# Blank rows of the experts' slots written by two indirect DMAs of GpSimd instead of eight register-addressed DMAs of SyncE

### What does this kernel compute?

```python
h = _layernorm(x, axis=-1) * (1 + ca) + sa
x = x + ga * _L0_attn_ref(h, L0_attn_Wq, L0_attn_bq, L0_attn_Wk, L0_attn_bk, L0_attn_Wv, L0_attn_bv)
h = _layernorm(x, axis=-1) * (1 + cb) + sb
x = x + gb * _L0_ffn_ref(h, L0_ffn_w_router, L0_ffn_w1, L0_ffn_b1, L0_ffn_w2, L0_ffn_b2)
# _L0_ffn_ref:
probs = jax.nn.softmax(logits, axis=-1)
topk_w, topk_idx = jax.lax.top_k(probs, TOP_K)
h = jax.nn.gelu(jnp.einsum('te,ieh->tih', xf, w1) + b1)
out = jnp.einsum('tih,ihe->tie', h, w2) + b2
out = jnp.sum(out * weights[..., None], axis=1)
```

### What does the change do?

The 8 unused tiles get fixed rows behind all regions (`slots` grows by 8 x 128 rows), which SyncE fills early. The 128 rows behind each expert's last one are written by two indirect DMAs of GpSimd: one writes one row from each of the 128 partitions (16 for each expert), the other one run of `BLANK_ROWS` = 8 rows from each. The source of the second is a tile of blank rows in the space of `h_hi` and `h_lo`, which SyncE fills. VectorE computes both index columns, and the tile codes get one more step that leads to the unused tiles.

```diff
+BLANK_ROWS = P * E // P
-BLANKS = 10
+BLANKS = 12
...
+        blank_rows = h_parts[:].rearrange("p a b -> p (a b)")[:, 0:BLANK_ROWS * ROW].bitcast(F32)
...
-        slots_dram = nc.dram_tensor("slots", (NSLOT, ROW), F32, kind="Internal").ap()
+        slots_dram = nc.dram_tensor("slots", (NSLOT + UNUSED * P, ROW), F32, kind="Internal").ap()
+        slot_runs = slots_dram.rearrange("(n j) r -> n (j r)", j=BLANK_ROWS)
@@ SyncE
+            sp.wait_ge(s("blank_ready"), 1)
+            sp.dma_start(slots_dram[NSLOT:].rearrange("(t p) r -> p t r", p=P),
+                         blank[:].rearrange("p (o r) -> p o r", o=1).to_broadcast([P, UNUSED, ROW])).then_inc(s("blank_tiles"), 16)
             sp.wait_ge(s("w1_joined"), 1)
...
                 if t == FULL:
                     sp.wait_ge(s("route_tiles"), 2)
-                    sp.wait_ge(s("blanks_written"), 16 * E)
+                    sp.wait_ge(s("blank_tiles"), 16)
+                    sp.wait_ge(s("blanks_written"), 32)
                     sp.wait_ge(s("placed_last"), 16 * TOPK * (NT - PLACED))
...
-            def write_blanks():
-
-                sp.wait_ge(s("blank_ready"), 1)
-                sp.wait_ge(s("route_blanks"), 1)
-                for e in range(E):
-                    n = 1 if e < E - 1 else UNUSED
-                    row = sp.value_load(blank_i[0:1, e:e + 1], min_val=0, max_val=NSLOT - n * P)
-                    sp.dma_start(slots_dram[bass.ds(row, n * P)].rearrange("(t p) r -> p t r", p=P),
-                                 blank[:].rearrange("p (o r) -> p o r", o=1).to_broadcast([P, n, ROW])).then_inc(s("blanks_written"), 16)
-
+            sp.wait_ge(s("m_filled"), NTH[("P", B - 1, 5)] + 1)
+            sp.dma_start(blank_rows.rearrange("p (n r) -> p n r", r=ROW),
+                         blank[:].rearrange("p (o r) -> p o r", o=1).to_broadcast([P, BLANK_ROWS, ROW])).then_inc(s("blank_filled"), 16)
...
-                if what == "tile" and n == BLANKS:
-                    write_blanks()
@@ GpSimd
+                    if n == BLANKS:
+                        pool.wait_ge(s("blank_filled"), 16)
+                        pool.wait_ge(s("route_blanks"), 1)
+                        nc.gpsimd.indirect_dma_start(
+                            out=slots_dram, out_offset=bass.IndirectOffsetOnAxis(ap=blank_i[:, 0:1], axis=0),
+                            in_=blank[:], in_offset=None).then_inc(s("blanks_written"), 16)
+                    if n == BLANKS + 1:
+                        pool.wait_ge(s("blanks_written"), 16)
+                        nc.gpsimd.indirect_dma_start(
+                            out=slot_runs, out_offset=bass.IndirectOffsetOnAxis(ap=blank_i[:, 1:2], axis=0),
+                            in_=blank_rows, in_offset=None).then_inc(s("blanks_written"), 16)
                     now = min(sent + 2, n)
@@ VectorE
-                            nc.vector.tensor_copy(blank_i[:], next_e[:, u]).then_inc(s("route_blanks"), 1)
+                            link(nc.vector.tensor_tensor(blank_t[:], next_e[:, u], blank_sel[:], ALU.mult))
+                            link(nc.vector.tensor_reduce(blank_f[:, 2:3], blank_t[:], AX.X, ALU.add))
+                            nc.vector.tensor_tensor(blank_f[:, 0:1], blank_f[:, 2:3], blank_j[:], ALU.add)
+                            link(nc.vector.tensor_scalar(blank_f[:, 1:2], blank_f[:, 2:3], 1.0 / BLANK_ROWS, 0.5 - 0.5 / BLANK_ROWS, ALU.mult, ALU.add))
+                            link(nc.vector.tensor_scalar(blank_f[:, 1:2], blank_f[:, 1:2], BIG, None, ALU.add))
+                            link(nc.vector.scalar_tensor_tensor(blank_f[:, 1:2], blank_f[:, 1:2], -BIG, blank_j[:], ALU.add, ALU.add))
+                            nc.vector.tensor_copy(blank_i[:], blank_f[:, 0:2]).then_inc(s("route_blanks"), 1)
```

More of the change, by code:

```diff
@@ L260, in build @@
         h_f = sb("h_f", [P, 2, GQ * P])
-        h_hi = sb("h_hi", [P, SEQ], F32R)
-        h_lo = sb("h_lo", [P, SEQ], F32R)
+        h_parts = sb("h_parts", [P, 2, SEQ], F32R)
+        h_hi, h_lo = h_parts[:, 0], h_parts[:, 1]
         qk = sb("qk", [P, 2, 4, SEQ], F32R)
@@ L294, in build @@
         count = sb("count", [P, E])
-        blank_i = sb("blank_i", [P, E], I32)
+        blank_at = sb("blank_at", [P, E])
+        blank_sel = sb("blank_sel", [P, E])
+        blank_t = sb("blank_t", [P, E])
+        blank_j = sb("blank_j", [P, 1])
+        blank_f = sb("blank_f", [P, 3])
+        blank_i = sb("blank_i", [P, 2], I32)
         upto_n = sb("upto_n", [P, LEVELS + 1, E])
@@ L298, in build @@
         end_t = sb("end_t", [P, 1 + LEVELS * E])
-        shift = sb("shift", [P, LEVELS, E])
+        shift = sb("shift", [P, LEVELS * E + 1])
         step = sb("step", [P, LEVELS * E])
@@ L350, in build @@
             "choice_made weight_sub weight_exp route_slots route_blanks diag_ready route_tiles blank_ready "
-            "blanks_written placed_first placed_last x_in_0 x_in_1 x_in_2 x_in_3 x_in_4 x_in_5 x_in_6 x_in_7 x_in_8 "
+            "blank_filled blank_tiles blanks_written placed_first placed_last x_in_0 x_in_1 x_in_2 x_in_3 x_in_4 x_in_5 x_in_6 x_in_7 x_in_8 "
             "xT_mm xT_ready hid_mm tile_weights gelu_ready "
@@ L417, in load_row @@
             def load_row(t):
-                return sp.value_load(row_i[0:1, t:t + 1], min_val=0, max_val=NSLOT - P)
+                return sp.value_load(row_i[0:1, t:t + 1], min_val=0, max_val=NSLOT + (UNUSED - 1) * P)
             def load_w1(t):
@@ L531, in _ @@
             nc.gpsimd.iota(iota_p[:], [[FULL, 2]], base=0, channel_multiplier=1, **f)
+            nc.gpsimd.iota(blank_at[:], [[-P // E, E]], base=0, channel_multiplier=1, **f)
             nc.gpsimd.iota(first_e[:], [[REGION, E]], base=0, channel_multiplier=0, **f)
@@ L538, in _ @@
             nc.gpsimd.iota(h2[:, :, D:D + 1], [[TOPK * P, NT], [1, 1]], base=0, channel_multiplier=TOPK, **f)
+            link(nc.gpsimd.memset(blank_sel[:], 1.0))
+            n = P // E
+            link(nc.gpsimd.affine_select(out=blank_sel[:], in_=blank_sel[:], compare_op=ALU.is_ge, fill=0.0, base=0,
+                                         pattern=[[-n, E]], channel_multiplier=1))
+            link(nc.gpsimd.affine_select(out=blank_sel[:], in_=blank_sel[:], compare_op=ALU.is_ge, fill=0.0, base=n - 1,
+                                         pattern=[[n, E]], channel_multiplier=-1))
             link(nc.gpsimd.memset(blank[:], 0.0))
@@ L949, in tile_steps @@
                 J = levels * E
-                end, dif = end_t[:, 0:1 + J], step[:, 0:J - 1]
+                end = end_t[:, 0:1 + J]
                 link(nc.vector.tensor_tensor(n_tiles[:, 0:levels], upto_n[:, 1:levels + 1], upto_n[:, 0:levels], ALU.subtract))
@@ L953, in tile_steps @@
                                                   0.0, ALU.mult, ALU.add))
[L954 to L957, removed]
+                nc.vector.tensor_tensor(shift[:, 0:J].rearrange("p (l e) -> p l e", e=E), upto_n[:, 0:levels],
+                                        end[:, 0:J].rearrange("p (l e) -> p l e", e=E), ALU.subtract)
+                link(nc.vector.tensor_scalar(shift[:, J:J + 1], end[:, J:J + 1], -1.0, BIG + E * REGION_TILES, ALU.mult, ALU.add))
+                link(nc.vector.tensor_tensor(step[:, 0:J], shift[:, 1:J + 1], shift[:, 0:J], ALU.subtract))
             def tile_codes(stage, levels):
                 J = levels * E
-                end, dif = end_t[:, 0:1 + J], step[:, 0:J - 1]
+                end, dif = end_t[:, 0:1 + J], step[:, 0:J]
                 me = iota_p[:, stage:stage + 1]
-                link(nc.vector.scalar_tensor_tensor(code_j[:, 0:J - 1], end[:, 1:J], me, dif, ALU.is_le, ALU.mult))
-                link(nc.vector.tensor_reduce(code[:], code_j[:, 0:J - 1], AX.X, ALU.add))
+                link(nc.vector.scalar_tensor_tensor(code_j[:, 0:J], end[:, 1:], me, dif, ALU.is_le, ALU.mult))
+                link(nc.vector.tensor_reduce(code[:], code_j[:, 0:J], AX.X, ALU.add))
                 link(nc.vector.tensor_tensor(code[:], code[:], me, ALU.add))
@@ L1052, in attend @@
                 if i == BIAS_STEP:
+                    link(nc.vector.tensor_tensor(blank_t[:], blank_at[:], blank_sel[:], ALU.mult))
+                    nc.vector.tensor_reduce(blank_j[:], blank_t[:], AX.X, ALU.add)
                     dve.wait_ge(s("bias_loaded"), 32)
```

### What did one profiled run look like?

The page is one execution under the profiler, slowest core; times in us unless marked ns, Lnnn a source line. Parts: engine busy times, 40 slices in busy tenths (PEclk is TensorE's granted clock), DMA queues, the critical chain, the costliest instruction groups (busy, mean ns, idle before and its releaser), DMA issues.

```text
span 346.0 us, 8781 instructions
## 1 busy us (share of the span) xinstructions
PE 318.3 (92%) x2494; PEld 299.0 (86%) x2494; DVE 247.8 (72%) x903; ACT 195.9 (57%) x517; POOL 179.4 (52%) x192
## 2 busy tenths in 40 slices
PE   7899999999998989999999999859999999999970
PEld 6757899978988779999999998859999999999960
DVE  5988898997887977899868567414444445889754
ACT  2456644466434375345557656516767677887850
POOL 5023004142028657167763647777798777455560
PEclk9999999999999999999999999969999999999995
DMA  7499000004201001015540656462212336665523
GB/s 197 123 295 255 2 0 3 0 3 161 85 1 34 31 0 56 11 39 155 168 104 16 174 141 181 128 152 79 83 41 71 96 87 207 194 191 155 171 82 115
DMA packets 40654, 35.34 MB, mean 102 GB/s; under 512 B 9264, under 2 KB 33072, under 8 KB 40608
## 3 DMA queue, kind: packets, MB, share of 16 engines
q1 hardware_dynamic: 35232, 25.60, 26.9%
q0 software_dynamic: 4320, 8.92, 7.6%
q10 hardware_dynamic: 1056, 0.26, 0.3%
HBM read 20.64 MB, written 14.12 MB: 100 GB/s over the span
## 4 chain that ended last, share of the span: by engine, by line
PE 64%; DVE 20%; issue 4%; DMA 4%; POOL 2%; SPq 2%; ACT 1%; DVEq 0%; POOLq 0%
PE ps_s L1323 16%; PE ps_t L1340 15%; PE ps_o L1250 10%; PE ps_t L1264 5%; PE ps_s L1158 3%; PE ps_s L1160 3%; PE ps_s L1159 3%; DVE nmax L992 2%; PE ps_s L1307 2%; DVE h_f L815 2%; DMA xs<-slots 2%; DVE h L762 2%; PE ps_m L1211 1%; POOL slots L579 1%; SPq L471 1%
## 5 line engine op out<-in xcount | busy, mean ns | idle before, releaser
L602 POOL DMA_INDIRECT pairs<-pT,dst_i x71 | 69.7, 982 | 34.8 <-DVE pT L1094 21.8
L579 POOL DMA_INDIRECT slots<-h,slot_i x64 | 62.3, 974 | 34.3 <-issue 17.9
L710 ACT ACTIVATE probs<-ps_s,w_t 128x128 f32<-128x128 f32 x220 | 62.7, 368 | 28.8 <-DVE w_t L1064 16.8
L1340 PE MATMUL ps_t<-w_sb,probs 128*128 x568 | 76.2, 278 | 1.2 <-DVE pT L1094 0.7
L1340 PEld LDWEIGHTS ps_t<-w_sb,probs 128*128 128x128 f32 x568 | 70.0, 194 | 1.7 <-issue 1.6
L1250 PE MATMUL ps_o<-v_sb,pT 128*128 128x128 f32 x512 | 62.6, 276 | 1.5 <-DVE x_sb L860 0.9
L1250 PEld LDWEIGHTS ps_o<-v_sb,pT 128*128 128x128 f32 x512 | 60.5, 192 | 3.9 <-DVE x_sb L860 1.7
L1323 PE MATMUL ps_s<-xT,w_t 128*128 128x128 f32 x440 | 59.8, 280 | 0.0
L1323 PEld LDWEIGHTS ps_s<-xT,w_t 128*128 128x128 f32 x440 | 55.2, 197 | 0.0
L674 ACT ACTIVATE probs<-ps_s,nmax 128x1024 f32<-128x1024 f32 x32 | 35.6, 1112 | 34.6 <-DVE nmax L992 33.2
L1094 DVE TENSOR_TENSOR pT<-ps_t,b_bc 128x128 f32<-128x128 f32 x71 | 20.7, 291 | 47.8 <-PE ps_t L1340 40.0
(11 more groups left out here) (182 smaller groups left out, 468.1 us busy)
## 6 DMA issues: line engine op xcount, KB each, us to landing
xs<-slots SPq DMA_DIRECT2D x71, 65.0 KB, 2.6
qk<-w_biased SPq DMA_DIRECT2D x16, 258.0 KB, 3.3
pT<-pairs SPq DMA_DIRECT2D x7, 512.0 KB, 4.3
w_biased<-w_sb SPq DMA_DIRECT2D x1, 2064.0 KB, 7.1
w_sb<-in_L_ffn_w_dram SPq DMA_DIRECT2D x1, 2048.0 KB, 14.3
out_dram<-x_sb SPq DMA_DIRECT2D x7, 256.0 KB
x_sb<-in_L_attn_x_dram SPq DMA_DIRECT2D x3, 512.0 KB, 3.8
pairs<-pT,dst_i POOLq DMA_INDIRECT x71, 3.2
```

The costliest lines, as they stand in the source:

```text
L579: nc.gpsimd.indirect_dma_start(out=slots_dram, out_offset=bass.IndirectOffsetOnAxis(ap=slot_i[:, k, first + t:first + t + 1], axis=0), in_ ...
L602: nc.gpsimd.indirect_dma_start(out=y_dram, out_offset=bass.IndirectOffsetOnAxis(ap=dst_i[:, u, 0:1], axis=0), in_=y_sb[:, u], in_offset=No ...
L710: ins = nc.scalar.activation(gT[:, t % 2, j * P:(j + 1) * P], ps_h(t)[:, j * P:(j + 1) * P], ACT.Gelu_apprx_tanh, bias=w1_of(t)[:, HID + j ...
L1340: ins = nc.tensor.matmul(ps_y(t - 1), gT[:, (t - 1) % 2, j * P:(j + 1) * P], w[:, bass.ds(at + j * D, D)], start=(j == 0), stop=(j == HB - 1))
```

### What were the times without the change?

| | before |
|---|---|
| time, median of 3 runs | 346.25 us |
| the profiled execution: its own time / its span | 347.96 us / 346.0 us |
| TensorE matmul busy | 318.3 us (92%) |
| VectorE busy | 247.8 us (72%) |
| ScalarE busy | 195.9 us (57%) |
| GpSimd busy | 179.4 us (52%) |
| mean granted TensorE clock | 0.977 |
| share of TensorE in the chain that ended last | 64% |
| `pairs` sends of GpSimd (L602) | 71 of 0.98 us |
| `slots` scatters of GpSimd (L579) | 64 of 0.97 us |
| `pT<-pairs` reads of SyncE (L457), 512 KB | 4.3 us from issue to landing |

### Did it help?

The edit cost 1.1% of the run time.

| | before | after |
|---|---|---|
| time, median of 4 runs | 346.24 us (345.76 to 346.33) | 350.38 us (348.77 to 351.44) |
| ratio of the times | | 1.0107, 95% interval 1.0061 to 1.0152 |
| the profiled execution: its own time / its span | 347.96 / 346.0 us | 350.37 / 348.6 us |

The change made the kernel slower by 4.1 us by the medians (1.2%), by 1.1% in the ratio of the table. The two traces differ by less, 2.6 us by their spans: the profiled execution of before took 1.7 us more than its median, that of after just its median.

The account below looks back on a forecast made before the run. It took the experts' token tiles as bound by the supply of xs, with SyncE's gain lost at GpSimd's queue. 346.25 + 0.4 (later wait end) + 2 (clock) = 348.6 us; it predicted 348.5 us, range 345.2 to 350.8 us.

Parts of the forecast that it names:

- The gain of SyncE: At the experts' token tiles, taking the blank stores off SyncE gives TensorE up to 5.4 + 2.7 = 8.1 us.
- The loss to VectorE: The new small operations of VectorE take back perhaps 0.5 us of TensorE's gain at the token tiles.
- The shift of GpSimd: Two more indirect DMAs in GpSimd's queue put every result send 2.5 us later, plus an estimated 0.5 us.
- The extra 0.5 us for the size of the second DMA: In GpSimd's queue, the second blank DMA is eight times as large, so an estimated 0.5 us was added.
- That the read was released by the 39th send before the change: The send starting at 281.15 us is the last that the first reading back of pairs, issued at 284.29 us, waits for.
- the prediction's own slack: At the first reading back of pairs: landing at 288.6 us, ScalarE's use at 290.69 us, so 2.1 us of slack.
- The wait: At the first reading back, TensorE's gain turns into about 8 us of waiting, ending about 0.4 us later than before.
- The clock: Behind the wait at the first reading back, an idle stretch that long should lower the clock again, costing about 2 us.
- the sum of the prediction: At the first reading back, 0.4 us of later wait end and 2 us of clock loss, added to 346.25 us.

### Why was the prediction right?

The prediction was 348.5 us in a range of 345.2 to 350.8 us, slower with a chance of 0.68; the kernel took 350.38 us against 346.24 us. The forecast 348.5 us is a ratio of 1.0065, within the measured interval of 1.0061 to 1.0152. The mechanism was as forecast: the relief of SyncE is eaten by a wait for GpSimd's queue further on. Two of its sizes were off and offset each other, as said below.

**The main cause.** The two blank DMAs lengthened GpSimd's queue of indirect DMAs by 2.5 us. SyncE's first reading back of `pairs` (the experts' results, which ScalarE then combines) needs the 39th result tile that this queue sends, and there the queue left less room than TensorE's lead of 5.3 us. In the changed kernel ScalarE stood idle for 5.16 us and TensorE for 4.34 us until it had landed. With 2.5 us taken out of the same queue again, by cutting another operation of GpSimd, the power for the routing weights, from 64 to 48 columns (which leaves out the weights of two token tiles), the kernel took 346.29 us, 4.1 us less than the change and as much as before (ratio 0.9977, 0.9947 to 1.0008). So the added queue time made the loss, and even without it the relief of SyncE gave nothing within the interval: TensorE still idled 3.19 us at the same place. With 8.85 us taken out (the power cut to 8 columns) it took 342.24 us, while the same cut in the kernel before changed nothing (ratio 1.0000, 0.9978 to 1.0023). With two more DMAs put into the queue it took 353.84 us. The 2.5 us cost more than themselves: between the changed kernel and the one with 2.5 us taken out, ScalarE's first use of the read differs by 2.3 us (290.68 against 288.35 us) and the transpose of tile 54 by 3.7 us (300.16 against 296.50 us), as TensorE had 1.2 us less lead at tile 51 (286.91 against 285.73 us) and lost more clock, with a granted clock of 0.62 against 0.83 from 291 to 300 us.

**The gain of SyncE was forecast as 8.1 us, and it came.** TensorE's idle time of 5.37 us behind the eight blank stores and the low clock behind it are gone. Between the tiles 16 and 22 the changed kernel gains 8.4 us on the one before.

**The loss to VectorE was forecast as 0.5 us; it was 2.75 us in the trace, and moving the index work gained nothing.** TensorE waited 1.87 instead of 0.74 us for VectorE, and the granted clock was 0.84 from 212 to 223 us; in three other runs with the same wait the clock was 1.00 there and about 1.2 us were lost at tile 16. With the index work moved to a later step that wait was 0.76 us, and TensorE waited 7.24 instead of 4.34 us at the read back, which was issued 1.9 us later (288.48 against 286.58 us) for a reason that stays open; the kernel took 351.83 us (ratio 1.0125 against 1.0107 for the change). Whatever TensorE gains or loses ahead of this point does not reach the end as long as the queue of GpSimd decides there.

**The shift of GpSimd was forecast as 3.0 us; it was 2.9 us.** The 39th send started at 284.08 instead of 281.15 us. The extra 0.5 us for the size of the second DMA was wrong: it occupied GpSimd for 0.96 us like every other. Of the 0.4 us beyond two DMAs, 0.3 us are the later start of the last scatters (202.57 against 202.27 us).

**That the read was released by the 39th send before the change was wrong, by about 0.6 us.** With the 39th send 5.9 us earlier in the kernel before, the read was issued at 283.55 instead of 284.29 us and TensorE's own tiles were as much earlier: it followed SyncE's order of tile loads. The queue was ready 0.65 us ahead of the read: where the read does wait for the 39th send it is issued 2.49 us behind its start (284.13 - 281.64 us with the 2.5 us taken out of the queue), and 281.15 + 2.49 = 283.64 us. With the 2.1 us from the landing to ScalarE's use, the prediction's own slack, that makes some 2.7 us of room, about half of TensorE's lead.

**The wait was forecast as 8 us; it was 5.16 us on ScalarE and 4.34 us on TensorE.** ScalarE was ready for the read at 285.5 us (290.68 - 5.16) instead of the 283.1 us forecast, because TensorE's lead was 5.3 and not 7.6 us, and the read landed 0.9 us earlier than forecast, at 290.7 instead of 291.6 us. Most of these 0.9 us are the 0.65 us that the queue had been ready ahead of the read. Lead and wait together left TensorE 1.0 us ahead (5.30 - 4.34) where the prediction had it 0.4 us behind.

**The clock was forecast to cost 2 us behind the wait; it cost more, and this is the term that was mis-sized.** From tile 51 to tile 54 the changed kernel loses 7.56 us on the one before, of which 4.34 us are the wait and 3.2 us are left; the granted clock from 291 to 300 us was 0.62, which is 9 x 0.38 = 3.4 us. At tile 52 the changed kernel was 0.17 us behind the one before (294.28 against 294.11 us), two tiles later 2.26 us. Worked out in the same way, 1.9, 2.9 and 2.5 us were lost behind the waits of 3.19, 7.24 and 7.88 us of three variants, so the two longest waits cost no more clock than the one of 4.34 us. That the sum of the prediction (2.4 us) fits the traces (2.3 us at tile 54) is in part luck: 1.4 us too much for the wait net of TensorE's lead stand against 1.2 us too little for the clock.

**Of the +4.1 us measured 1.5 us are not in the traces,** which differ by 2.6 us. The rows of before come from an execution of 347.96 us, 1.7 us above its median of 346.24 us. Two later sets of thirteen executions of the kernel before took 345.56 to 347.97 us and 345.91 to 347.99 us, so such an execution is within its spread; their medians are 346.75 and 346.64 us, and against these the change costs 3.6 to 3.7 us. A sum of differences between rows is short by that much, when the rows of before come from a long execution and the median does not. What makes the executions of before differ by up to 2.4 us stays open.

### What carries over to other kernels?

Before work is moved off an engine that is waited for, look up the next place where the engine that gains has to meet another one, and read the slack there: here 5.3 us of lead were carried over 29 tiles and lost at one read that depended on a queue without any idle time to spare. Work given to an engine whose rows all show the same short gap (0.30 us here) is paid in full by whoever waits for the last of its queue, however little the engine's share of busy time is (52%). And count a wait of TensorE with what follows it: here TensorE came out of the wait 1.0 us ahead, and the 3.2 us of low clock behind it made that a loss.

### What did the runs show of the hardware?

An indirect DMA occupies GpSimd for 0.96 us, and 1.26 us from start to start, whether it carries 65 KB or 520 KB; only the landing differs, 2.4 against 3.5 us. The Trainium skill says in "Perfetto Trace Analysis", section "DMA Instruction — SWDGE (GPSIMD)", that the profiler's end of such a row is the end of writing the descriptors and not of moving the data; the rows here agree, as both are 0.96 us long and the landings are 2.4 and 3.5 us. In "DMA: Bandwidth & Descriptors", section "Anatomy of one DMA — SWDGE (gpsimd) path", the Trainium skill gives 2.0 us plus the bytes over 436e3 per us for one such DMA. An estimate by that is 2.2 us for the small one (66,560 bytes) and 3.2 us for the large one (532,480 bytes). The trace has 2.4 and 3.5 us, so it agrees within 0.3 us.

The power operation of GpSimd takes 1.73 us for 8 columns, 8.13 us for 48 and 10.58 us for 64: about 0.16 us for each further column on 128 partitions. It was the longest single item in the queue that decided here.

The granted clock does not follow from the length of a wait alone. Behind a wait of TensorE of 1.87 us it was 0.84 over 212 to 223 us in the changed kernel, and behind the same wait 1.00 in three runs of it, two with GpSimd's power operation cut short and one with two more DMAs in its queue. Behind the waits of 3.19 and 4.34 us it was 0.83 and 0.62 from 291 to 300 us.
